# A transformer tower on one core: the second layer's feed-forward output product as three float16 products of split operands

## The chip, the cores and the metric

The kernel runs on one NeuronCore of one Trainium2 chip. The metric is the device time of one execution in microseconds (us); lower is better. The engines that matter below are TensorE (PE in the profile, its weight loads PEld), VectorE (DVE), ScalarE (ACT), GpSimd (POOL) and the DMA queue that SyncE (SP) feeds.

## The reference

A batch of 32 sequences of 375 tokens (every second of 750, in segments), width 192, passes through a segment softmax, a gated linear attention, a mixture of 8 experts with a shared expert, then a second layer: a quantised 12-head attention with an integer approximation of softmax, and a feed-forward block. Only the last block's second product is changed:

```python
h = jax.nn.gelu(jnp.einsum('td,hd->th', xt, in_weight) + in_bias, approximate=False)   # 192 -> 768
out = jnp.einsum('th,ho->to', h, out_weight)                                           # 768 -> 192
```

## The kernel before, in words

The program is four stages with a barrier between them: the first layer (to about 1050 us), the routed experts (to about 1435 us), a pass that adds the expert outputs and takes the norm statistics, and the second layer (from about 1600 us to the end). There is no scheduler: each engine's instruction list is written out by hand, and semaphores (`Signal`; `nth(b, k)` is the count after the k-th event of batch b) tie them together. Every engine works strictly in its own order.

The second layer is software-pipelined over the batches. The function `step(b, ...)` exists once on each engine. It walks through 9 slots `s` of 4 places `k`, 36 places in all. At each place PE issues one matmul of shifted scores of batch b (`shifted_scores`, L1901, read by ACT in `weights`, L2089) and one of plain scores of batch b+1 (`scores`, L1879, read by DVE's row maximum in `maxima`, L2197). Each of the two has two PSUM banks, so the scores of a place wait for the maximum of two places before:

```python
if n >= 2 or not first:
    pe.wait_ge(max_ready.sem, max_ready.nth(b, n - 1))
```

Between these places stand the other parts: the weighted sum of values (`weigh_values`, L1915), the projections of queries and keys of batch b+2 (`queries_keys`, L1853 to L1855), the values of batch b+1 (`values`, L1862 to L1864), and of older batches f = b-1 and e = b-2: `project_out(f)` (L1923, slots 2 and 3), the norm (`norm_statistics`, `normalise` on DVE, `norm_transposes` on PE at slot 5, L1930), `ffn_in(f, i)` for six blocks i of 128 hidden features (L338, slots 6 to 8), and `ffn_out(e, t)` for three token tiles t at slot 1, 3 and 4 (place 3). `ffn_out(e, t)` is the changed product: six float32 matmuls of 128x128 by 128x192, added in PSUM, each of which the trace shows as two. DVE's `add_ffn` (L2256) takes each result away.

ACT's `gelu(f, i)` (L2102) writes the six hidden blocks as float32 into `act6`, which is the buffers `hid` and `att`. POOL's part of a step is: `maxima_parts(b, 1)` (five small operations from L1782, which feed `maxima_rows` at slot 2), `add_bias`, three splits of the queries and keys of batch b+2 into float16 parts (L1771 a conversion, L1773 a subtraction), `deviation`, `statistics`, and `maxima_parts(b+1, 0)`.

The tail of the second layer runs the same step without new batches: step 31 has no scores, step 32 has only the end of batch 31's attention, its `ffn_in`, and batch 30's `ffn_out`; step 33 only `ffn_out(31, t)`.

The weights of the product, `wout1`, 576 KB, are loaded in the first stage by SP, after the first chunks of the other weights.

Of the kernel before, what the change touches and what calls it, by code (L numbers as in the profile page):

```python
# [5 lines left out]
ALU = mybir.AluOpType  # L6
# [11 lines left out]
P = 128  # L18
# [92 lines left out]
def tower(nc, x, w_a, w_b, we_a, we_b, w_down_e, wq_a, wq_b, w_down0, w_out1, w_o, consts, params, out):  # L111
# [15 lines left out]
    with ctx:  # L127
# [25 lines left out]
        wout1 = sb("wout1", [P, HT1, D])  # L153
# [113 lines left out]
        act6 = [hid[:, j, :] for j in range(3)] + [att[:, j, :] for j in range(3)]  # L267
# [101 lines left out]
        s_const = sig("const_landed", 3 * 16)  # L369
        s_weights = sig("weights_landed", 3 * 16)  # L370
# [3 lines left out]
        s_prep = sig("prepared", 22)  # L374

        with nc.Block() as block:
            @block.sync
            def _(sp):
                sp.dma_start(cst[:], consts).then_inc(s_const.sem, 16)
                sp.dma_start(par[:], params).then_inc(s_const.sem, 16)  # L380
                sp.dma_start(wo[:], w_o).then_inc(s_const.sem, 16)
                sp.wait_ge(s_const.sem, s_const.nth(0))

            @block.vector
            def _(dve):
                dve.wait_ge(s_const.sem, s_const.nth(0))
                nc.vector.tensor_copy(id16[:], ident).then_inc(s_prep.sem, 1)
                nc.vector.tensor_tensor(ahead[:], mask, ident, ALU.subtract).then_inc(s_prep.sem, 1)
                nc.vector.tensor_scalar(neg_bf[:], par[:, V_BF:V_BF + 1], -1.0, None, ALU.mult).then_inc(s_prep.sem, 1)
                nc.vector.tensor_scalar(neg_sg[:], par[:, V_SG:V_SG + 1], -1.0, None, ALU.mult).then_inc(s_prep.sem, 1)  # L390
                nc.vector.tensor_copy(filled[:], cst[:, K_CAP:K_CAP + E0]).then_inc(s_prep.sem, 1)
                nc.vector.memset(absmax[:], 0.0).then_inc(s_prep.sem, 1)
                nc.vector.memset(everyone[:], 1.0).then_inc(s_prep.sem, 1)
                nc.vector.memset(largest[:], 0.0).then_inc(s_prep.sem, 1)
                for p in range(2):
                    nc.vector.tensor_scalar(mark[p][:, :, :, 0], cst[:, K_OWN:K_OWN + 2 * NT].rearrange("p (t i) -> p t i", i=2),
                                            float(2 * N * (p - 2)), None, ALU.add).then_inc(s_prep.sem, 1)
# [3 lines left out]
                last.then_inc(s_prep.sem, 1)  # L401
                nc.vector.memset(nobody[:, :, :, 1], 0.0).then_inc(s_prep.sem, 1)

            @block.gpsimd
            def _(pool):
                for padded in (xs, xsT_b, qd, kd, hnT_b):
                    nc.gpsimd.memset(padded[:], 0.0).then_inc(s_prep.sem, 1)
                nc.gpsimd.memset(ones[:], 1.0).then_inc(s_prep.sem, 1)
                nc.gpsimd.memset(nothing[:], 0.0).then_inc(s_prep.sem, 1)
                nc.gpsimd.memset(neghalf[:], -0.5).then_inc(s_prep.sem, 1)  # L410
                nc.gpsimd.memset(prob[:], 0.0).then_inc(s_prep.sem, 1)
                nc.gpsimd.memset(vals[:, :, D:D + 1], 1.0).then_inc(s_prep.sem, 1)
# [4 lines left out]
        xsTa_ready = sig("xsTa_ready")  # L417
        xsTb_ready = sig("xsTb_ready")
# [8 lines left out]
        ln_stat = [sig(n, 2) for n in ("ln0_stat", "ln1_stat", "ln2_stat")]  # L427
        ln_rstd = [sig(n, 2) for n in ("ln0_rstd", "ln1_rstd", "ln2_rstd")]
# [22 lines left out]
        hnTa_ready = sig("hnTa_ready")  # L451
        hnTb_ready = sig("hnTb_ready")
# [41 lines left out]
        with nc.Block() as block:  # L494
            @block.sync
            def _(sp):
# [54 lines left out]
                sp.dma_start(wout1[:], w_out1).then_inc(s_weights.sem, 16)  # L551
# [29 lines left out]
            def _(pool):  # L581
# [14 lines left out]
                def front_rstd(b, n):  # L596
                    pool.wait_ge(ln_stat[n].sem, ln_stat[n].nth(b))
                    stand(pool)
                    nc.gpsimd.tensor_scalar(vars_[n][:], mvs[n][:, :, 1], 1e-5, None, ALU.add).then_inc(ln_rstd[n].sem, 1)
                    pool.wait_ge(ln_rstd[n].sem, ln_rstd[n].nth(b, 1))  # L600
                    nc.gpsimd.tensor_tensor(rstds[n][:], vars_[n][:], neghalf[:], ALU.pow).then_inc(ln_rstd[n].sem, 1)
# [53 lines left out]
            def _(pe):  # L655
# [18 lines left out]
                def segment_scores(q):  # L674
                    pe.wait_ge(xsTa_ready.sem, xsTa_ready.nth(q))
                    pe.wait_ge(xsTb_ready.sem, xsTb_ready.nth(q))
# [57 lines left out]
                def project_out(l):  # L734
                    pe.wait_ge(hnTa_ready.sem, hnTa_ready.nth(l))
                    pe.wait_ge(hnTb_ready.sem, hnTb_ready.nth(l))
# [110 lines left out]
            def _(act):  # L847
# [5 lines left out]
                def copy_segments(q):  # L853
                    act.wait_ge(xsT_psum.sem, xsT_psum.nth(q, 1))
                    nc.scalar.activation(xsT_a[:], F[0][:, 0:N], ACT.Copy).then_inc(xsTa_ready.sem, 1)
# [45 lines left out]
                def scale_and_shift(l):  # L901
                    act.wait_ge(xnT_psum[1].sem, xnT_psum[1].nth(l, 1))
                    nc.scalar.activation(hnT_a[:], L[0][:, 0:N], ACT.Identity, scale=par[:, V_GA:V_GA + 1],
                                         bias=par[:, V_BA:V_BA + 1]).then_inc(hnTa_ready.sem, 1)
# [59 lines left out]
            def _(dve):  # L964
# [9 lines left out]
                def statistics(b, n, src):  # L974
                    for t in range(NT):
                        last = nc.vector.bn_stats(sts[n][:, t, :], src[:, t, :])
                    last.then_inc(ln_stat[n].sem, 1)

                def aggregate(b, n):
                    dve.wait_ge(ln_stat[n].sem, ln_stat[n].nth(b, 1))  # L980
# [3 lines left out]
                    last.then_inc(ln_stat[n].sem, 1)  # L984

                def normalise(b, n, src, dst):
                    dve.wait_ge(ln_rstd[n].sem, ln_rstd[n].nth(b))
# [12 lines left out]
                def copy_segments(q):  # L1000
                    dve.wait_ge(xsT_psum.sem, xsT_psum.nth(q, 2))
                    nc.vector.tensor_copy(xsT_b[0:HALF], F[1][0:HALF, 0:N]).then_inc(xsTb_ready.sem, 1)
# [67 lines left out]
                def scale_and_shift(l):  # L1070
                    dve.wait_ge(xnT_psum[1].sem, xnT_psum[1].nth(l, 2))
                    nc.vector.tensor_scalar(hnT_b[0:HALF], L[1][0:HALF, 0:N], par[0:HALF, V_GB:V_GB + 1],
                                            par[0:HALF, V_BB:V_BB + 1], ALU.mult, ALU.add).then_inc(hnTb_ready.sem, 1)
# [170 lines left out]
        y_sent = [sig("y_even_sent", 64), sig("y_odd_sent", 64)]  # L1244
        NPAIR = NTILE // 2

        with nc.Block() as block:
            @block.sync
            def _(sp):
# [14 lines left out]

                sp.wait_ge(table_step.sem, table_step.nth(0))
# [82 lines left out]
            def _(act):  # L1348
# [16 lines left out]

                silus(0, 0)
# [15 lines left out]
            def _(dve):  # L1382
# [65 lines left out]
                with dve.Fori(1, NPAIR) as k:  # L1448
                    k = Batch(k)
                    hidden(k, 0)  # L1450
                    hidden(k, 1)

# [188 lines left out]
        gelu_ready = sig("gelu_ready", HT1)  # L1641
        out_done = sig("out_done", NT)
# [13 lines left out]
        with nc.Block() as block:  # L1656
# [97 lines left out]
            def _(pool):  # L1754
# [48 lines left out]

                def step(b, attn, nxt, n2, n3, f):
# [11 lines left out]
                    if nxt:  # L1816
                        maxima_parts(b + 1, 0)

# [21 lines left out]
            def _(pe):  # L1840
# [229 lines left out]
            def _(act):  # L2070
# [27 lines left out]
                def gelu(f, i, q, e):  # L2098
# [3 lines left out]
                    nc.scalar.activation(act6[i], Q[q], ACT.Gelu,  # L2102
# [328 lines left out]
```

## Time and profile before

| what | value |
|---|---|
| median of 3 runs | 2884.92 us (2884.64 to 2887.78) |
| the profiled execution | 2884.62 us |
| its span, first to last instruction | 2882.8 us |
| PE busy | 2490.1 us (86%) |
| DVE busy | 2036.1 us (71%) |
| ACT busy | 1406.9 us (49%) |
| POOL busy | 1222.2 us (42%) |
| 2200 to 2300 us (second layer): PE, DVE, ACT, POOL busy | 96.38, 83.39, 67.69, 23.58 us |

The profiled execution takes 1.8 us more than its span, and lies 0.3 us under the median. [...]

### The profile page before, as it was taken

Reading aid. Unit: us, or ns where it says so; the run is one execution under the profiler, and the core shown is the slowest. Engines: PE = TensorE matmul, PEld = TensorE weight load, DVE = VectorE, ACT = ScalarE, POOL = GpSimd, SP = SyncE. Lnnn points to the kernel's source line nnn. Section 1 sums busy time; section 2 is a strip of 40 time slices with the busy share of each in tenths; the row PEclk is TensorE's granted clock in tenths of the full one; section 3 lists DMA queues with packets and bytes.
Section 4 is the critical chain, followed back from the end, with each engine's and each line's share of the span. In section 5 each row is a group of like instructions: output and inputs, shape, how many; then the busy total and the mean of one; then the engine's idle time right before and its main releaser. Section 6 shows DMA issues by size and latency. Waiting matters only on the chain. (4 is left out here: it accounts for less than half of the span.)

```text
span 2882.8 us, 61511 instructions
## 1 busy us (share of the span) xinstructions
PE 2490.1 (86%) x17032; PEld 1620.7 (56%) x17033; DVE 2036.1 (71%) x5676; ACT 1406.9 (49%) x2863; POOL 1222.2 (42%) x1873
## 2 busy tenths in 40 slices
PE   4699999999999958999700289999999999999998
PEld 3578888878888735767500025554444444554545
DVE  4678888888888733333278478888888888888873
ACT  3334444444444313444323066666666666666664
POOL 1356666566666634666667222222222222222210
PEclk9799999999999979999855589999999999999999
DMA  3233232322323224555388222222222222222210
GB/s 123 76 118 88 72 88 70 82 82 74 89 71 89 68 84 121 135 132 138 99 266 258 62 64 76 73 68 74 75 75 71 72 70 71 73 73 71 75 47 18
DMA packets 338909, 261.61 MB, mean 91 GB/s; under 512 B 166848, under 2 KB 300000, under 8 KB 338720
## 3 DMA queue, kind: packets, MB, share of 16 engines
q1 hardware_dynamic: 312736, 219.75, 28.6%
q0 software_dynamic: 26112, 41.13, 4.4%
q8 instruction: 28, 0.46, 0.1%
q14 instruction: 33, 0.27, 0.0%
HBM read 105.46 MB, written 123.83 MB: 80 GB/s over the span
## 5 line engine op out<-in xcount | busy, mean ns | idle before, releaser
L2089 ACT ACTIVATE big<-ps,cst 128x384 int32<-128x384 f32 x1152 | 603.6, 577 | 265.7 <-PE ps L1901 263.3
L2197 DVE TENSOR_REDUCE negmax<-ps 128x1 f32<-128x384 f32 x1152 | 582.4, 547 | 123.7 <-PE ps L1879 119.9
L338 PE MATMUL ps<-ffx,wa_hi 128*128 128x384 f16 x1152 | 377.2, 328 | 8.2 <-DVE h L1152 5.9
L1782 POOL TENSOR_SCALAR nmf<-negmax 128x24 f32<-128x24 f32 x64 | 17.0, 266 | 579.1 <-DVE negmax L2197 579.1
L1915 PE MATMUL ps<-big 128*32 128x384 f32 x2304 | 246.4, 500 | 0.4 <-ACT big L2089 0.4
L918 ACT ACTIVATE silu<-ps 128x384 f32<-128x384 f32 x192 | 94.3, 491 | 252.8 <-PE ps L338 252.5
L782 PE MATMUL ps<-wdown,gu 128*128 128x192 f32 x1152 | 203.7, 328 | 1.8 <-DVE pos_odd L1123 1.1
L1441 DVE TENSOR_TENSOR gu<-ps,stacks 128x512 f32<-128x512 f32 x56 | 58.8, 1051 | 199.3 <-PE ps L1319 199.3
L338 PEld LDWEIGHTS ps<-ffx,wa_hi 128*128 128x128 f16 x1152 | 112.3, 97 | 145.8 <-issue 81.0
L782 PEld LDWEIGHTS ps<-wdown,gu 128*128 128x128 f32 x1152 | 189.8, 191 | 2.4 <-issue 1.2
L338 PE MATMUL ps<-ffx,wb_lo 128*128 128x384 f16 x576 | 188.2, 327 | 0.0
L338 PE MATMUL ps<-ffx,wb_hi 128*128 128x384 f16 x576 | 188.1, 326 | 0.0
L338 PE MATMUL ps<-ffx,wa_lo 128*128 128x384 f16 x576 | 187.9, 326 | 0.0
L1879 PE MATMUL ps<-stacks 48*128 48x384 f16 x576 | 166.4, 342 | 20.0 <-DMA stacks<-parts_scratch 13.4
L1845 PE MATMUL ps<-id,qnat 128*128 128x128 f16 x192 | 17.2, 229 | 183.0 <-DVE qnat L2181 182.7
L1901 PE MATMUL ps<-stacks 64*128 64x384 f16 x576 | 158.9, 331 | 17.4 <-ACT big L2089 12.2
L1901 PE MATMUL ps<-gu 64*128 64x384 f16 x576 | 157.3, 331 | 14.6 <-ACT big L2089 13.8
L1879 PE MATMUL ps<-gu 48*128 48x384 f16 x576 | 160.3, 332 | 0.6 <-DVE negmax L2197 0.6
L1331 PE MATMUL ps<-wdown_e,gu 128*128 x896 | 154.9, 326 | 2.4 <-issue 2.4
L1331 PEld LDWEIGHTS ps<-wdown_e,gu 128*128 128x128 f32 x896 | 148.6, 190 | 10.6 <-issue 2.7
L1298 POOL DMA_INDIRECT routed_y_scratch<-hid,owner_even x112 | 108.4, 968 | 62.9 <-issue 27.5
L1144 DVE TENSOR_TENSOR gu<-ps,silu 128x384 f32<-128x384 f32 x192 | 106.3, 553 | 40.3 <-ACT silu L918 26.7
(350 smaller groups left out, 6222.8 us busy)
## 6 DMA issues: line engine op xcount, KB each, us to landing
big<-routed_y_scratch SPq DMA_DIRECT2D x32, 576.0 KB, 4.9
h_scratch<-h SPq DMA_DIRECT2D x48, 288.0 KB, 4.4
h2r<-h_scratch SPq DMA_DIRECT2D x32, 288.0 KB, 4.2
base_scratch<-h SPq DMA_DIRECT2D x32, 288.0 KB
big<-base_scratch SPq DMA_DIRECT2D x32, 288.0 KB, 3.0
h_even<-h_scratch SPq DMA_DIRECT2D x32, 288.0 KB, 2.8
parts_scratch<-decay SPq DMA_DIRECT2D x96, 96.0 KB, 1.7
parts_scratch<-qk_min SPq DMA_DIRECT2D x192, 48.0 KB, 2.0
```

What stands on the lines that cost most here:

```text
L338: last = nc.tensor.matmul(out_, w, a, start=i == 0, stop=i == len(terms) - 1)
L782: last = nc.tensor.matmul(D3[:, t, 0:D], gu[:, j, cols(t)], wdown0[:, j, :], start=j == 0, stop=j == HS0 - 1)
L918: nc.scalar.activation(silu[:, i % 2, :], G[i % 2][:, 0:N], ACT.Silu).then_inc(silu_ready.sem, 1)
L1144: nc.vector.tensor_tensor(gu[:, i, :], U[i % 2][:, 0:N], silu[:, i % 2, :], ALU.mult).then_inc(hid_ready.sem, 1)
L1298: nc.gpsimd.indirect_dma_start(yt_dram[:, :], to, y_tile[p][:, c, :], None).then_inc(y_sent[p].sem, 16)
L1331: last = nc.tensor.matmul(Y4[:, t, 0:D], h_tile[p][j][:, cols(t)], wdown_e[:, bass.ds(e + j, 1), :], start=j == 0, stop=j == 1)
L1441: nc.vector.tensor_tensor(fourth(h_tile[p][0]), by_token(UT[p]), by_token(s_tile[p][0]), ALU.mult).then_inc(hid1_ready.sem, 1)
L1879: nc.tensor.matmul(S[n % 2], st_[r, h // 2, cols(s % NT)], st_[r, NG + h // 2, :], start=True, stop=True).then_inc(s_psum.sem, 1)
L1901: nc.tensor.matmul(T[n % 2], st_[r, NG + h // 2, cols(s % NT)], st_[r, h // 2, :], start=True, stop=True).then_inc(sT_psum.sem, 1)
L1915: last = nc.tensor.matmul(ct[k * 32:k * 32 + 32], v1[par_][m][:, at:at + 2 * DH], pT[(4 * s + k) % 12].bitcast(F32), start=m == 0, stop=m ...
L2089: nc.scalar.activation(pT[n % 12], T[n % 2], ACT.Relu, scale=LOG2E * BITS, bias=cst[:, K_QSC:K_QSC + 1]).then_inc(p_ready.sem, 1)
L2197: nc.vector.tensor_reduce(negmax[:, s % NT, h % 2, h // 2:h // 2 + 1], S[n % 2], AX.X, ALU.max, negate=True).then_inc(max_ready.sem, 1)
```

## The change

The product is computed from float16 parts: hidden = hi + lo and weight = hi + lo, and hi·hi + hi·lo + lo·hi takes the place of the float32 product (lo·lo is left out). The weights are split once, the hidden blocks in each step.

```diff
-        wout1 = sb("wout1", [P, HT1, D])
+        wout_hi, wout_lo = (sb(n, [P, HT1, D], F16) for n in ("wout_hi", "wout_lo"))
...
-        act6 = [hid[:, j, :] for j in range(3)] + [att[:, j, :] for j in range(3)]
+        act_hl = [w[:, j, :].bitcast(F16) for w in (hid, att) for j in range(3)]
+        act_hi = [w[:, 0:N] for w in act_hl]
+        act_lo = [w[:, N:2 * N] for w in act_hl]
+        flat_down0 = wdown0[:].rearrange("p a n -> p (a n)")
+        gelu_out = [flat_down0[:, i * N:(i + 1) * N] for i in range(3)]
...
-                sp.dma_start(wout1[:], w_out1).then_inc(s_weights.sem, 16)
...
+                for k in range(2):
+                    sp.dma_start(wout_raw[k], wout_part(w_out1, k)).then_inc(wout_landed.sem, 16)
...
+                act.wait_ge(wout_landed.sem, wout_landed.nth(0))
+                for k in range(2):
+                    nc.scalar.activation(wout_part(wout_hi, k), wout_raw[k], ACT.Copy).then_inc(wout_split.sem, 1)
...
+                def split_hidden(f, i):
+                    pool.wait_ge(gelu_ready.sem, gelu_ready.nth(f, i + 1))
+                    stand(pool)
+                    nc.gpsimd.tensor_copy(act_hi[i], gelu_out[i % 3]).then_inc(act_split.sem, 1)
+                    pool.wait_ge(act_split.sem, act_split.nth(f, 2 * i + 1))
+                    nc.gpsimd.tensor_tensor(act_lo[i], gelu_out[i % 3], act_hi[i], ALU.subtract).then_inc(act_split.sem, 1)
...
+                    if f is not None:
+                        for i in range(HT1):
+                            split_hidden(f, i)
...
                 def ffn_out(e, t, q):
+                    if t == 0:
+                        pe.wait_ge(act_split.sem, act_split.nth(e))
                     for j in range(HT1):
-                        last = nc.tensor.matmul(Q[q][:, 0:D], act6[j][:, cols(t)], wout1[:, j, :],
-                                                start=j == 0, stop=j == HT1 - 1)
+                        hi, lo = act_hi[j][:, cols(t)], act_lo[j][:, cols(t)]
+                        nc.tensor.matmul(Q[q][:, 0:D], hi, wout_hi[:, j, :], start=j == 0, stop=False)
+                        nc.tensor.matmul(Q[q][:, 0:D], hi, wout_lo[:, j, :], start=False, stop=False)
+                        last = nc.tensor.matmul(Q[q][:, 0:D], lo, wout_hi[:, j, :], start=False, stop=j == HT1 - 1)
...
+                    if i >= 3:
+                        act.wait_ge(act_split.sem, act_split.nth(f, 2 * (i - 2)))
-                    nc.scalar.activation(act6[i], Q[q], ACT.Gelu,
+                    nc.scalar.activation(gelu_out[i % 3], Q[q], ACT.Gelu,
```

The weights are now loaded at the start of the experts' stage, where ACT converts them (two operations of 576 columns) ahead of its first `silus`; DVE subtracts (two more) behind its last `hidden`. Six pairs of semaphores are also joined into one each (for instance `xsTa_ready` and `xsTb_ready`), which frees names for the new ones.

On PE, `ffn_out(e, 0)` stands behind the third projection of queries and keys, before the next place's scores (`stacks` and `gu` are the operands of the scores, `qT` those of the projection). Before the change:

```order
L1855 MATMUL ps<-qT,qb_hl 128x384
L1982 REGISTER_ALU
L1946 MATMUL ps<-wout,hid 128x192 x3
L1946 MATMUL ps<-wout,att 128x192 x3
L1900 REGISTER_ALU
L1901 MATMUL ps<-stacks 128x384
```

And now (the first six of its 18 matmuls):

```order
L1879 MATMUL ps<-qT,qb_hl 128x384
L2010 REGISTER_ALU
L1970 ISA
L1973 MATMUL ps<-wout_hi,hid 128x192
L1974 MATMUL ps<-wout_lo,hid 128x192
L1975 MATMUL ps<-wout_hi,hid 128x192
L1973 MATMUL ps<-wout_hi,hid 128x192
L1974 MATMUL ps<-wout_lo,hid 128x192
L1975 MATMUL ps<-wout_hi,hid 128x192
```

Nothing moved on PE; six float32 matmuls became 18 in float16, behind one new wait for POOL's splits.

On POOL, at the end of a step behind `maxima_parts(b+1, 0)` (whose last operation writes `nm_a`), where the step ended before, there are now twelve operations, of which these are the first five; the buffer `wdown` here holds ACT's float32 result:

```order
L1808 TENSOR_TENSOR nm_a<-nmr,nm_a 128x6x4
L1819 ISA
L1821 CAST hid<-wdown 128x384
L1822 ISA
L1823 TENSOR_TENSOR hid<-wdown,hid 128x384
L1819 REGISTER_ALU
L1821 CAST hid<-wdown 128x384
L1822 REGISTER_ALU
L1823 TENSOR_TENSOR hid<-wdown,hid 128x384
L1819 REGISTER_ALU
L1821 CAST hid<-wdown 128x384
```

The next step's `maxima_parts(b, 1)`, `add_bias` and splits stand behind them.

## Rows read from the trace of the kernel before

**Rows 1.** The page, chain that ended last: share of the span by line.

```profile
PE ps L1915 8%; PE ps L1946 7%; PE ps L1901 7%; PE ps L338 6%; PE ps L1923 4%; PE ps L1879 3%; ACT big L2089 1%; PE ps L1853 1%; ACT qT L2073 1%; DVE negmax L2197 1%; PE ps L1930 1%; PE ps L1855 1%; PE ps L1854 1%; PE ps L1845 1%; DVE xn L2169 0%
```

**Rows 2.** Timeline of PE, slots 1 to 2: start us, us, engine, line, operands, count.

```profile
2227.69 1.14 PE L1946 MATMUL ps<-wout,hid 128*128 128x192 f32 x6
...
2229.74 0.33 PE L1901 MATMUL ps<-gu 64*128 64x384 f16 x1
```

**Rows 3.** Timeline of PE, slots 4 to 5, float16 matmuls of 192 columns.

```profile
2243.19 0.25 PE L1862 MATMUL ps<-qa_hi,qT 128*128 128x192 f16 x1
2243.27 0.25 PE L1863 MATMUL ps<-qa_lo,qT 128*128 128x192 f16 x1
...
2243.53 0.33 PE L1901 MATMUL ps<-gu 64*128 64x384 f16 x1
```

**Rows 4.** Timeline of PE, slots 3 to 5 of the same step.

```profile
2236.61 1.24 PE L1946 MATMUL ps<-wout,hid 128*128 128x192 f32 x6
...
2238.76 0.33 PE L1879 MATMUL ps<-stacks 48*128 48x384 f16 x1
...
2238.98 0.33 PE L1879 MATMUL ps<-stacks 48*128 48x384 f16 x1
...
2244.83 0.54 PE L1930 MATMUL ps<-cst,xn 128*128 128x128 f32 x3
```

**Rows 5.** Timeline of DVE, the same slots; in brackets idle time and what ended it.

```profile
2236.28 0.36 DVE L2224 TENSOR_TENSOR h<-ps,h 128x192 f32<-128x192 f32 x1 [0.81 <-PE ps L1923]
...
2237.93 0.99 DVE L2197 TENSOR_REDUCE negmax<-ps 128x1 f32<-128x384 f32 x2
...
2244.30 0.41 DVE L2187 SCALAR_TENSOR_TENSOR big<-ps,qscale,par 128x192 f32<-128x192 f32 x1
```

**Rows 6.** Timeline of POOL, from slot 8 of a step to slot 2.

```profile
2221.59 0.25 POOL L1782 TENSOR_SCALAR nmf<-negmax 128x12 f32<-128x12 f32 x1 [10.18 <-DVE negmax L2197]
...
2227.73 0.50 POOL L1771 CAST qk_min<-silu 128x384 f16<-128x384 f32 x1 [0.44 <-ACT silu L2080]
2228.31 0.92 POOL L1773 TENSOR_TENSOR qk_min<-silu,qk_min 128x384 f16<-128x384 f32 x1
```

**Rows 7.** Timeline of ACT: second and last gelu, and a query projection.

```profile
2213.84 0.58 ACT L2102 ACTIVATE hid<-ps,par 128x384 f32<-128x384 f32 x1 [0.36 <-PE ps L338]
...
2221.38 0.59 ACT L2102 ACTIVATE att<-ps,par 128x384 f32<-128x384 f32 x1
...
2226.86 0.67 ACT L2080 ACTIVATE silu<-ps,par,qscale 128x384 f32<-128x384 f32 x1 [0.38 <-PE ps L1855]
```

**Rows 8.** Timeline of all engines, step 31, a DVE and a POOL operation together.

```profile
2819.93 1.41 POOL L1764 TENSOR_TENSOR h<-h,par 128x576 f32<-128x576 f32 x1
...
2820.57 0.99 DVE L2212 TENSOR_TENSOR qd<-qd,sinv 128x192 f32<-128x192 f32 x1
```

**Rows 9.** Timeline of DVE, slots 7 and 8.

```profile
2215.41 0.35 DVE L2212 TENSOR_TENSOR qd<-qd,sinv 128x192 f32<-128x192 f32 x1
...
2217.48 0.45 DVE L2177 TENSOR_SCALAR xn<-xn 128x576 f32<-128x576 f32 x1
```

**Rows 10.** Timeline of PE, slot 0 of the next step, second place.

```profile
2221.63 0.33 PE L1879 MATMUL ps<-stacks 48*128 48x384 f16 x1
```

**Rows 11.** Timeline of the tail: first gelu of batch 31, its product's first tile.

```profile
2866.42 0.58 ACT L2102 ACTIVATE hid<-ps,par 128x384 f32<-128x384 f32 x1 [1.96 <-PE ps L338]
...
2872.17 1.21 PE L1946 MATMUL ps<-wout,hid 128*128 128x192 f32 x6 [0.76 <-ACT att L2102]
```

**Rows 12.** PE by stretches: window, its length, PE busy (count), granted clock, DMA share, GB/s.

```profile
1422.00:1423.00 1.00, 0.67 (x5) 1.00 0.06 23
...
1426.00:1427.00 1.00, 0.00 (x0) 0.50 0.23 83
```

**Rows 13.** Timeline of ACT, first stage and experts' stage.

```profile
20.05 1.16 ACT L851 ACTIVATE wa_hi<-gu 128x1152 f16<-128x1152 f32 x1 [0.65 <-DMA gu<-w_b]
...
1093.02 0.60 ACT L1353 ACTIVATE stacks<-ps 128x512 f32<-128x512 f32 x1 [35.43 <-PE ps L1319]
```

More of the change, by code:

```diff
@@ L367, in staged @@
             return at[:, k * wide:k * wide + chunks[n][k][1].shape[1]]
-        s_const = sig("const_landed", 3 * 16)
-        s_weights = sig("weights_landed", 3 * 16)
+        s_const = sig("weights_landed", 3 * 16)
+        s_weights = Signal(s_const.sem, 2 * 16, 3 * 16)
         s_stage = [sig("staged_even", 32), sig("staged_odd", 32)]
@@ L400, in _ @@
                                                    None, ALU.add)
-                last.then_inc(s_prep.sem, 1)
-                nc.vector.memset(nobody[:, :, :, 1], 0.0).then_inc(s_prep.sem, 1)
+                last.then_inc(passed, 1)
+                nc.vector.memset(nobody[:, :, :, 1], 0.0).then_inc(passed, 1)
             @block.gpsimd
@@ L406, in _ @@
                 for padded in (xs, xsT_b, qd, kd, hnT_b):
[L407 to L412, printed above, removed]
+                    nc.gpsimd.memset(padded[:], 0.0).then_inc(passed, 1)
+                nc.gpsimd.memset(ones[:], 1.0).then_inc(passed, 1)
+                nc.gpsimd.memset(nothing[:], 0.0).then_inc(passed, 1)
+                nc.gpsimd.memset(neghalf[:], -0.5).then_inc(passed, 1)
+                nc.gpsimd.memset(prob[:], 0.0).then_inc(passed, 1)
+                nc.gpsimd.memset(vals[:, :, D:D + 1], 1.0).then_inc(passed, 1)
         x_landed = sig("x_landed", 32)
         xsT_psum = sig("xsT_psum", 2)
-        xsTa_ready = sig("xsTa_ready")
-        xsTb_ready = sig("xsTb_ready")
+        xsT_ready = sig("xsT_ready", 2)
         scores0 = sig("scores0")
@@ L426, in tower @@
         h1_ready = sig("h1_ready")
-        ln_stat = [sig(n, 2) for n in ("ln0_stat", "ln1_stat", "ln2_stat")]
-        ln_rstd = [sig(n, 2) for n in ("ln0_rstd", "ln1_rstd", "ln2_rstd")]
+        ln_step = [sig(n, 4) for n in ("ln0_step", "ln1_step", "ln2_step")]
         xn_ready = [sig(n) for n in ("xn0_ready", "xn1_ready", "xn2_ready")]
@@ L450, in tower @@
         hn_step = sig("hn_step", 3)
-        hnTa_ready = sig("hnTa_ready")
-        hnTb_ready = sig("hnTb_ready")
+        hnT_ready = sig("hnT_ready", 2)
         wo_psum = sig("wo_psum")
@@ L734, in project_out @@
                 def project_out(l):
[L735 to L736 removed]
+                    pe.wait_ge(hnT_ready.sem, hnT_ready.nth(l))
                     for t in range(NT):
@@ L854, in copy_segments @@
                     act.wait_ge(xsT_psum.sem, xsT_psum.nth(q, 1))
-                    nc.scalar.activation(xsT_a[:], F[0][:, 0:N], ACT.Copy).then_inc(xsTa_ready.sem, 1)
+                    nc.scalar.activation(xsT_a[:], F[0][:, 0:N], ACT.Copy).then_inc(xsT_ready.sem, 1)
                 def segment_exp(s):
@@ L976, in statistics @@
                         last = nc.vector.bn_stats(sts[n][:, t, :], src[:, t, :])
-                    last.then_inc(ln_stat[n].sem, 1)
+                    last.then_inc(ln_step[n].sem, 1)
                 def aggregate(b, n):
-                    dve.wait_ge(ln_stat[n].sem, ln_stat[n].nth(b, 1))
+                    dve.wait_ge(ln_step[n].sem, ln_step[n].nth(b, 1))
                     stand(dve)
@@ L983, in aggregate @@
                         last = nc.vector.bn_aggr(mvs[n][:, t, :], sts[n][:, t, :])
-                    last.then_inc(ln_stat[n].sem, 1)
+                    last.then_inc(ln_step[n].sem, 1)
                 def normalise(b, n, src, dst):
-                    dve.wait_ge(ln_rstd[n].sem, ln_rstd[n].nth(b))
+                    dve.wait_ge(ln_step[n].sem, ln_step[n].nth(b))
                     for t in range(NT):
@@ L1244, in tower, with wout_part @@
         y_sent = [sig("y_even_sent", 64), sig("y_odd_sent", 64)]
+        wout_landed = sig("wout_landed", 2 * 16)
+        wout_split = sig("wout_split", 2 * 2)
+        wout_raw = [w[:].rearrange("p t n -> p (t n)") for w in (hn, xn)]
         NPAIR = NTILE // 2
+        def wout_part(w, k):
+            return w[:, 3 * k:3 * k + 3, :].rearrange("p a n -> p (a n)")
         with nc.Block() as block:
@@ L1451, in _ @@
                     hidden(k, 1)
+                dve.wait_ge(wout_split.sem, wout_split.nth(0, 2))
+                for k in range(2):
+                    nc.vector.tensor_tensor(wout_part(wout_lo, k), wout_raw[k], wout_part(wout_hi, k),
+                                            ALU.subtract).then_inc(wout_split.sem, 1)
         y_landed = [sig("y_even_landed", 16), sig("y_odd_landed", 16)]
@@ L1641, in tower @@
         gelu_ready = sig("gelu_ready", HT1)
+        act_split = sig("act_split", 2 * HT1)
         out_done = sig("out_done", NT)
```

36 lines of the change are left out of this document (17 added, 19 removed).

## The prediction

> **What bounds the kernel now.** I read the chain of waits first. It gives the changed product, L1946, 7% of the span, all as PE time [rows 1], so a faster product looks like a direct gain. But the chain names one engine per moment and does not say how far behind the next one is. So I read PE's timeline of one step of the second layer against DVE's. In slots 0 to 2 PE sets the pace: DVE is idle again and again until PE delivers, the last time for 0.81 us at 2236.28 [rows 5]. From there it is the other way round. The end of `project_out` at 2236.28 hands DVE a block of work (residual, statistics, two queued row maxima, the inverse of the context, normalisation, values) that runs without an idle gap to the scaling of the values, which ends at 2244.30 + 0.41 = 2244.71 [rows 5]. PE's `norm_transposes` need that and start at 2244.83 [rows 4]. Inside the block the same is seen: DVE's maxima of slot 3, places 2 and 3, run from 2237.93 to 2238.92 [rows 5], and the scores that wait for the second of them start at 2238.98 [rows 4], 0.06 us later. The reader is to see that two of the three groups of the changed product, those at slots 3 and 4, lie inside this DVE block, and one, at slot 1, before it.
>
> **The product itself.** Now: the group at slot 1 starts at 2227.69 and the next matmul at 2229.74, 2.05 us [rows 2]; the one at slot 3, behind a float16 matmul of the scores, takes 2238.76 - 2236.61 = 2.15 us [rows 4]. After: 18 float16 matmuls of 128x192. The values are that shape, with a stationary operand of their own each time, and follow at 0.08 us; two of them and the gap to the next scores take 2243.53 - 2243.27 = 0.26 us, so about 0.083 each and 0.10 for the gap [rows 3]. That makes 18 x 0.083 + 0.10 = 1.59 us. The gain is 0.46 us at slot 1 and 0.56 us at each of the other two, 1.58 us a step.
>
> **What of it reaches the end of a step.** Slot 1: all 0.46 us. DVE's idle time of 0.81 us before 2236.28 is larger than that, so its block starts 0.46 us earlier with PE. Slot 3: the scores of slot 4, place 1, still wait for the maximum that ends 2.64 us after the block's start, where PE had 0.06 us to give. Nothing. Slot 4: `norm_transposes` still wait for the values, 8.43 us after the block's start. Nothing. The bounds are 0 and the whole 1.12 us; I take 0, since DVE has no gap into which an earlier result could go. This holds for the 29 steps in which scores of a next batch stand (products of batches 0 to 28).
>
> **POOL's new work.** One conversion and one subtraction of 128x384 are on POOL already: 0.50 us, and 2228.31 + 0.92 - 2227.73 = 1.50 us for the pair with the gap [rows 6]. The first starts 0.20 us after ACT's result (2226.86 + 0.67 = 2227.53 against 2227.73) [rows 6, 7]. Gelus two to six come in 2221.38 - 2213.84 = 7.54 us, 1.9 us apart [rows 7], so POOL keeps up and finishes the last split at 2221.97 + 0.20 + 1.50 = 2223.7. That lies in an idle stretch of 10.18 us that ended at 2221.59 [rows 6]. Behind it are queued `maxima_parts`, `add_bias` and the splits of queries and keys, 2 us late at first; their waits on ACT's results (0.44 us before the row at 2227.73, and more ahead of it) take most of it up. The product waits for the splits at 2227.69 [rows 2]: 4 us of cover. ACT's fourth gelu waits for the first split, three gelus before: also covered. I cost all this at nothing; without the cover each us would go straight to PE.
>
> **What POOL does to DVE.** In step 31 POOL's addition runs from 2819.93 to 2821.34, and DVE's L2212, two operands in SBUF, begun at 2820.57, takes 0.99 us [rows 8] instead of the 0.35 us it takes with POOL quiet [rows 9]: it ends 0.22 us after POOL. The new splits now meet such operations in slots 7 and 8. The second split's subtraction would run from 2213.84 + 0.58 + 0.20 + 0.58 = 2215.20 to 2216.12 and hold L2212 of 2215.41 to 2216.34, 0.58 us late; the third likewise holds L2177 of 2217.48 for up to 0.9 us [rows 7, 9]. DVE has idle time of its own in slot 8 to absorb part; what is late next is the maximum needed by the scores at 2221.63 [rows 10]. I get 0.05 to 0.15 us there. The bounds are 0 and 0.9 us; I take 0.10.
>
> [...]
>
> **The tail.** Step 31 (batch 29): no scores, DVE is free, all three groups count: -1.6 us. Step 32 (batch 30): -1.6 us, but the product follows the last gelu at once, so one pair of POOL, 1.5 us, stands open: 0. Step 33 (batch 31): gelus now come faster than POOL splits. The first ends at 2866.42 + 0.58 = 2867.00; six pairs end at 2867.20 + 9.0 = 2876.2, where the product started at 2872.17 [rows 11]: +4.0; three groups: -1.6. PE is then idle for about 5 us. [...] Together +3.4.
>
> **The rest.** The weights' load leaves the first stage, where ACT waits 0.65 us for another piece of weights [rows 13]: between 0 and -0.65, I take -0.3. In the experts' stage ACT waits 35.43 us before its first `silus` [rows 13]; a load and two conversions fit. DVE's two subtractions stand behind its last work there, while POOL still sends rows. Joined semaphores: 0.
>
> **Sum.** 29 x (-0.46 + 0.10) = -10.4; -1.6; 0; +3.4; -0.3: -8.9 us. From the profiled 2884.62 us that is 2875.7, and with the median 0.3 us above it, 2876 us.
>
> **The rivals.**
> Likeliest, 0.57: as above, only slot 1 counts. With the lock at 0 to 0.25 us and the tail at 0 to +5: 2870 to 2882.
> First rival, 0.12: the DVE block does move up. For it speaks that PE has other work waiting there (its own busy share is 96%) and that the chain gives L1946 to PE; against it the 0.06 us at 2238.98. All three groups: 29 x (1.58 - 0.10) = 42.9, with the rest 2843 us; with half of it, about 2859.
> Second rival, 0.21: POOL's holds on DVE reach PE, at 0.35 to 0.5 us a step. For it: DVE has only small gaps in slots 6 and 7. Against: PE's waits for DVE there lie mostly before the first split. 29 x (-0.46 + 0.45) = 0, with the rest 2886 us.
> Third rival, other side, 0.10: POOL becomes late for the product. The last five splits must be done by 2227.69; from the end of the second gelu, 2214.62 with the 0.20 us, that allows 2.6 us a pair. If DVE's operations hold POOL as POOL holds DVE, and the pair takes 2.8 us instead of 1.5, the product starts 1.0 us late in each step: 29 x (1.0 - 0.36) = +18.6, slower: about 2905 us. It decides from 2.6 us a pair. Below that, nothing is seen.
>
> **How the numbers follow.** A measurement of this kernel tells a change from about 0.2%, 5.8 us, so faster is below 2879.2 and slower above 2890.7. Faster: 0.45 of the likeliest's 0.57 and all of the first rival, 0.57. Same: the other 0.12 and the second rival, 0.33. Slower: 0.10. The range 2858 to 2887 holds the likeliest, the second rival and the milder half of the first; it leaves out about 0.16.
>
> **What would show it.** Per step: the product at slot 1 takes 1.6 us; PE waits on DVE at slot 4 and at `norm_transposes` about 0.5 us each more than before; a batch takes 0.35 us less. L2212 or L2177 in slots 7 and 8 is longer than 0.35 and 0.45 us. POOL's pairs take 1.5 us, the last ends 4 us before the product. In the tail ACT's last gelu is followed by a PE gap of 4 to 5 us. I am wrong if DVE shows idle time inside its block (first rival), if scores of slots 7 to 0 wait longer for maxima (second), or if the product waits for a split (third).

## The result: slower by 1%, and the profile after

The kernel after takes 2912.88 us (median of 4 runs, 2912.19 to 2918.66), the kernel before 2885.19 us (4 runs beside it, 2884.64 to 2887.78): a ratio of 1.0099, 95% interval 1.0086 to 1.0111. It is 27.7 us slower, where 8.9 us less was forecast. The profiled execution of after has a span of 2910.2 us; before had 2882.8.

The chain of waits after, by line, read against [rows 1]:

```profile
PE ps L1939 5%; DVE negmax L2227 5%; PE ps L1925 4%; PE ps L1947 4%; PE ps L342 4%; PE ps L1903 2%; DVE big L2217 1%; PE ps L1877 1%; DVE xn L2271 1%; DVE st L2260 1%; DVE qd L2236 1%; DVE xn L2199 1%; DVE qd L2242 1%; PE ps L1973 1%; ACT big L2117 1%
```

The product (now L1973 to L1975) has left the head of the chain. In its place stands `negmax`, the row maxima on DVE, L2227 now (L2197 before), with 5% where it had 1%. That is not yet a cause. To find the place, I took the start of one operation that stands once in every step, GpSimd's first scaling of the maxima (`nmf`, 24 columns). Rows 14 to 17 of its 32 in the kernel after:

```profile
2142.20 0.28 POOL L1796 TENSOR_SCALAR nmf<-negmax 128x24 f32<-128x24 f32 x1 [7.53 <-DVE negmax L2227]
2179.35 0.28 POOL L1796 TENSOR_SCALAR nmf<-negmax 128x24 f32<-128x24 f32 x1 [7.59 <-DVE negmax L2227]
2220.46 0.28 POOL L1796 TENSOR_SCALAR nmf<-negmax 128x24 f32<-128x24 f32 x1 [7.53 <-DVE negmax L2227]
2257.61 0.28 POOL L1796 TENSOR_SCALAR nmf<-negmax 128x24 f32<-128x24 f32 x1 [7.59 <-DVE negmax L2227]
```

The steps take 37.15, 41.11 and 37.15 us. Before they took 37.53 and 37.47 in turn. So one step in two is 0.38 us shorter, near the forecast's 0.36, and the other is 1.4 to 3.9 us longer: twelve steps of 38.9 to 41.4 us, every one at a place where the loop over two batches goes round (it has 13 rounds, and goes back 12 times). The three parts of the difference, with the last `nmf` at 2831.44 (before: 2807.37) and the first at 1653.66 (before: 1657.11):

| stretch, us | before | after | difference |
|---|---|---|---|
| start of the program to the first `nmf` | 1657.1 | 1653.7 | -3.4 |
| first to last `nmf`, 31 steps | 1150.3 | 1177.8 | +27.5 |
| last `nmf` to the end | 75.4 | 78.8 | +3.3 |

What happens where the loop goes round, on DVE:

```profile
2190.14 1.00 DVE L2227 TENSOR_REDUCE negmax<-ps 128x1 f32<-128x384 f32 x2
2194.12 2.18 DVE L2227 TENSOR_REDUCE negmax<-ps 128x1 f32<-128x384 f32 x4 [2.98 <-issue]
```

and on PE, the row that waited for it:

```profile
2194.73 0.50 PE L1903 MATMUL ps<-gu 48*128 48x384 f16 x1 [1.58 <-DVE negmax L2227]
```

```profile
DVE negmax L2227 <- issue: 37.7, 12, 3.4
```

The queue that carries the engines' instructions points at the reason. Its row before (packets, MB, share), and after:

```profile
q14 instruction: 33, 0.27, 0.0%
```

```profile
q14 instruction: 93, 0.76, 0.1%
```

Sixty packets more of 8.2 KB, five for each of the twelve waits. I read this as the loop's instructions being fetched anew each time round, which the experiments test. Why it is five packets each time stays open.

The wait has a second price. PE by stretches around the same wait (window, its length, PE busy (count), granted clock, DMA share, GB/s):

```profile
2192.00:2193.00 1.00, 1.00 (x15) 1.00 0.54 140
2193.00:2194.00 1.00, 0.15 (x1) 1.00 0.04 10
2194.00:2195.00 1.00, 0.27 (x1) 0.74 0.03 8
2195.00:2196.00 1.00, 1.00 (x5) 0.50 0.00 0
...
2201.00:2202.00 1.00, 1.00 (x10) 0.85 0.36 118
2202.00:2203.00 1.00, 1.00 (x14) 1.00 0.00 0
```

PE idles for 1.58 us, its granted clock falls from 1.00 to 0.50, and stays there for some 7 us of work after the maxima have come. So it does at four of the twelve waits; at six others it is at 0.50 for about 3.5 us, and comes to it up to 2 us later. At the remaining two, at 2041.42 and 2505.62, it stayed at 1.00:

```profile
2041.00:2042.00 1.00, 0.00 (x0) 1.00 0.00 0
2042.00:2043.00 1.00, 0.97 (x5) 1.00 0.02 8
2043.00:2044.00 1.00, 1.00 (x11) 1.00 0.00 0
```

How many matmuls start in a us depends on their shapes: with the clock at 1.00 one of 384 columns is followed after 0.16 us (2238.34 to 2238.50), one of 192 after 0.08 us (2238.75 to 2238.83), and at 0.50 one of 192 after 0.16 us (2903.10 to 2903.26). Their own rows are longer, 0.33 and 0.25 us at 1.00, so the busy share is near 1.00 at either clock and does not tell the pace. Stretches of much the same work are to be compared by their counts: the six windows from 2195 to 2201 hold 38 of them, the six from 2042 to 2048, where the clock stayed up, 63. Those two steps took 38.89 and 38.90 us, 1.8 over a step without a wait (37.06, shown below), though the waits themselves were the longest (3.45 us); the six with the short fall took 39.8 to 40.3, the four with the long one 41.1 to 41.4. So the fetch alone costs 1.8 us and the fall of the clock 0.9 to 2.5 more; over the twelve, an estimate from these steps, some 22 us and some 16. What decides whether the clock falls, and for how long, the runs don't show: a wait of 2.98 us brought it down and one of 3.45 did not.

### The profile page after: what moved, and what is told of

It is laid out like the page before. It is cut to its first block and busy times, and to the rows that moved or that the text cites. A ratio compares the mean times of both kernels' runs of the same rounds, so it can differ in the third digit from the quotient of the medians.

```text
span 2910.2 us, 63718 instructions
## 1 busy us (share of the span) xinstructions
PE 2485.8 (85%) x17608; PEld 1586.1 (55%) x17609; DVE 2070.5 (71%) x5678; ACT 1409.6 (48%) x2865; POOL 1496.7 (51%) x2257
## 5 line engine op out<-in xcount | busy, mean ns | idle before, releaser
L2227 DVE TENSOR_REDUCE negmax<-ps 128x1 f32<-128x384 f32 x1152 | 580.4, 545 | 136.3 <-PE ps L1903 96.1
L1939 PE MATMUL ps<-big 128*32 128x384 f32 x2304 | 252.7, 511 | 0.4 <-ACT big L2117 0.4
L1903 PE MATMUL ps<-gu 48*128 48x384 f16 x576 | 171.0, 345 | 21.6 <-DVE negmax L2227 21.4
L1925 PE MATMUL ps<-stacks 64*128 64x384 f16 x576 | 167.2, 342 | 17.2 <-ACT big L2117 12.1
L2132 ACT ACTIVATE wdown<-ps,par 128x384 f32<-128x384 f32 x192 | 111.8, 582 | 93.3 <-PE ps L342 92.8
L1304 POOL DMA_INDIRECT routed_y_scratch<-hid,owner_even x112 | 108.2, 966 | 62.9 <-issue 27.5
```

Source lines behind the costliest of these rows:

```text
L1304: nc.gpsimd.indirect_dma_start(yt_dram[:, :], to, y_tile[p][:, c, :], None).then_inc(y_sent[p].sem, 16)
L1903: nc.tensor.matmul(S[n % 2], st_[r, h // 2, cols(s % NT)], st_[r, NG + h // 2, :], start=True, stop=True).then_inc(s_psum.sem, 1)
L1925: nc.tensor.matmul(T[n % 2], st_[r, NG + h // 2, cols(s % NT)], st_[r, h // 2, :], start=True, stop=True).then_inc(sT_psum.sem, 1)
L1939: last = nc.tensor.matmul(ct[k * 32:k * 32 + 32], v1[par_][m][:, at:at + 2 * DH], pT[(4 * s + k) % 12].bitcast(F32), start=m == 0, stop=m ...
L2132: nc.scalar.activation(gelu_out[i % 3], Q[q], ACT.Gelu, bias=par[:, V_IN + i:V_IN + i + 1]).then_inc(gelu_ready.sem, 1)
L2227: nc.vector.tensor_reduce(negmax[:, s % NT, h % 2, h // 2:h // 2 + 1], S[n % 2], AX.X, ALU.max, negate=True).then_inc(max_ready.sem, 1)
```

## The experiments

Each experiment puts the named edit into one of the two kernels, on top of padding where the text says so. "Padding" is a number of bare semaphore increments on VectorE, in the experts' stage, where it idles, of the kind that the kernel already uses. What it changes is where VectorE's later instructions stand in their list. That list, counted in the programs as built:

```
VectorE's instructions          before   after
first layer's loop, start          322     322
first layer's loop, length         277     284   (7 more register operations: joined signals)
experts' stage                              +2   (the two subtractions for wout_lo)
second layer's loop, start        1305    1314
second layer's loop, length        276     276
```

**Padding the changed kernel, and the kernel before.** First edit, in the kernel after; second edit, in the kernel before:

```diff
                     nc.vector.tensor_tensor(wout_part(wout_lo, k), wout_raw[k], wout_part(wout_hi, k),
                                             ALU.subtract).then_inc(wout_split.sem, 1)
+                for _ in range(24):
+                    stand(dve)
```

```diff
                     hidden(k, 0)
                     hidden(k, 1)
+                for _ in range(9):
+                    stand(dve)
```

> The changed kernel with 24 more VectorE instructions (bare semaphore increments, which nothing waits for) behind its last subtraction in the experts' stage, where VectorE then idles. Nothing of the second layer changes except that its VectorE loop stands 24 places later in VectorE's instruction list (place 1338 in place of 1314). Theory A (VectorE's instructions are not there when its loop branches back, because the loop lies over one more block of fetched instructions than before): the 12 long steps go, every step of the loop takes 37.15 us, the instruction queue falls from 93 packets to about 33, and the time is 2912.9 less about 37 = 2873 to 2877 us. Rival B (the 3 us in front of negmax are a hold by GpSimd's new work or a semaphore that the splits delay, and only look like waiting for issue): nothing changes, 2912 us and 12 waits. Rival C (TensorE's clock falls by itself, from the thinner float16 products, and the wait is its follower): nothing changes either, 2912 us.

> The kernel before, with float32 product and all, and 9 more VectorE instructions (bare semaphore increments) behind VectorE's loop of the experts' stage, so that its second-layer loop starts at place 1314 of the list, as in the changed kernel. Theory A: the same 12 stalls of about 3 us with the same fall of the granted clock appear in a kernel that has none of the change: 2885 + 12 x about 3 = 2915 to 2922 us. Rivals B and C (GpSimd's splits, the float16 products): no change, 2885 us.

The padded kernel after: 2873.65 us, 0.9957 of the kernel before (0.9943 to 0.9971; before 2885.67 us on that chip). Its list of waits has no line of `negmax` for issue, and its steps are 37.15 and 37.06 us throughout; rows 16 to 18 of its 32 `nmf`:

```profile
2201.88 0.28 POOL L1798 TENSOR_SCALAR nmf<-negmax 128x24 f32<-128x24 f32 x1 [7.53 <-DVE negmax L2229]
2239.03 0.28 POOL L1798 TENSOR_SCALAR nmf<-negmax 128x24 f32<-128x24 f32 x1 [7.58 <-DVE negmax L2229]
2276.09 0.28 POOL L1798 TENSOR_SCALAR nmf<-negmax 128x24 f32<-128x24 f32 x1 [7.53 <-DVE negmax L2229]
```

The padded kernel before: 2915.0 us, 1.0098 (1.0081 to 1.0115), with nothing of the change in it. Its line in the list of waits and its instruction queue:

```profile
DVE negmax L2199 <- issue: 39.7, 12, 3.7
```

```profile
q14 instruction: 93, 0.76, 0.1%
```

Theory A (the loop's instructions are fetched again at its end) holds in both directions: with the loop at place 1314 either kernel has twelve waits and 93 packets, at 1305 and 1338 there is no such wait and there are 33 packets. Rival B (a hold by GpSimd or a late semaphore) and rival C (the clock falls by itself) fall: 24 instructions that do nothing take 39 us away (2912.88 and 2873.65), and 9 that do nothing add 29 us to a kernel without the change.

**How far the place has to move.** The same padding, 128 and 152 instructions in place of 24:

> The changed kernel with 128 such instructions. Theory A with blocks of 128 instructions as the unit that counts: the loop lies over as many blocks as without them, 12 stalls, about 2912 us. Theory A with blocks of 256: the loop's start is half a block further, it fits again, no stalls, 2873 to 2877 us. Rivals B and C: 2912 us. Read with the first of these runs: if that is fast and this one slow, the unit is 128; if both are fast, 256.

> The changed kernel with 152 = 24 + 128 more VectorE instructions, the loop at place 1466. If stalls return with a period of 128 instructions in the loop's place (1305 and 1338 without them, 1314 and 1442 with), this one has none: 2873 us. Rival: any place far enough down the list stalls, and the fast places are few; then 12 stalls, about 2911 us.

With 128: 2909.13 us, 1.008 (1.006 to 1.0099), the twelve waits again, and 95 packets on the instruction queue:

```profile
DVE negmax L2229 <- issue: 37.4, 12, 3.5
```

With 152: 2877.5 us, 0.9957 (0.9942 to 0.9972), no waits, 34 packets. The loop's start and what it does:

| start of the loop in VectorE's list | 1305 | 1314 | 1338 | 1442 | 1466 |
|---|---|---|---|---|---|
| waits at the loop's end | 0 | 12 | 0 | 12 | 0 |
| packets on the instruction queue | 33 | 93 | 33 | 95 | 34 |

A shift by 128 keeps the behaviour, with waits (1314, 1442) and without (1338, 1466). By the expectation of the run with 128 instructions, blocks of 256 would have given it no waits, and it had twelve. Beyond that the five places settle little: a period of 128 fits them, and so does one of 64. How many instructions a packet holds, and from which place on the waits begin, was not measured, and why a loop of 276 instructions is fetched again from one place and not from another was not shown.

**One part of the change, and all of it but the product.** In the kernel before, the load of `wout1` moved to the experts' stage, where ACT's first `silus` now wait for it (two signals of the start share a semaphore for that); and in the kernel after, the float32 product put back, splits and all, with 26 instructions of padding:

```diff
-                sp.dma_start(wout1[:], w_out1).then_inc(s_weights.sem, 16)
...
+                sp.dma_start(wout1[:], w_out1).then_inc(wout_landed.sem, 16)
                 sp.wait_ge(table_step.sem, table_step.nth(0))
```

```diff
...
-                        nc.tensor.matmul(Q[q][:, 0:D], hi, wout_hi[:, j, :], start=j == 0, stop=False)
-                        nc.tensor.matmul(Q[q][:, 0:D], hi, wout_lo[:, j, :], start=False, stop=False)
-                        last = nc.tensor.matmul(Q[q][:, 0:D], lo, wout_hi[:, j, :], start=False, stop=j == HT1 - 1)
+                        last = nc.tensor.matmul(Q[q][:, 0:D], act6[j][:, cols(t)], wout1[:, j, :],
+                                                start=j == 0, stop=j == HT1 - 1)
...
```

> The kernel before with one part of the change alone: the load of wout1 (590 KB) is taken out of the first layer's start and issued at the experts' stage, where the changed kernel loads it; the product stays float32, nothing else moves (two signals of the start share a semaphore to free one for it). The changed kernel began its second layer 3.4 to 4 us earlier than the kernel before. Theory D (the load held the first layer's start and its early steps): the second layer begins 2.5 to 4 us earlier, 2881 to 2883 us. Rival E (the joined signals and their shorter chains of waits give it): under 0.5 us, 2885 us.

> The changed kernel with the float32 product put back (gelus into the six float32 buffers, one matmul a pair, no splits on GpSimd), but the later load, the joined signals and their shorter waits kept, and 26 more VectorE instructions, so that VectorE's loop of the second layer starts at place 1338. Steps of 37.50 us and a tail of 75.4 as in the kernel before; what is left of a difference is the first layer's. If the joined signals gain about 2.5 us there: 2882 to 2883 where the kernel before has 2885. Rival: the second layer's earlier start (3 us in one profile of the change) was only the scatter between chips: equal to the kernel before within 1 us.

The load alone: 2884.61 us, 0.9993 (0.9983 to 1.0002), not to be told from nothing. All but the product: 2884.27 us, 0.9984 (0.9975 to 0.9993; before 2888.76 us), some 4.5 us less, with 2 to 7 us in the interval. Its steps are the old 37.54 and 37.47 us and its tail 75.4, so this comes from ahead of the second layer. A single profile can't size it: over the eleven profiles in which the first layer's code is that of the kernel after, the experts' stage began anywhere between 1047.8 and 1057.3 us (before: 1056.3). The padded kernel once more, on the same chip:

> The changed kernel with the 24 more VectorE instructions once more, as the control of this call: 0.9957 of the kernel before on another chip; 12.5 us under it here too. Against the run with all but the product, on the same chip, it is what the product alone is worth without the stalls: 28 steps of 0.40 us, less 2.3 us of tail, some 9 us.

It took 2879.5 us, 0.9964 (0.9951 to 0.9978): 9.3 us under the kernel before where 12.5 were expected, and 4.8 us under the kernel with all but the product where 9 were. Its steps gave what was forecast (37.15 and 37.08), but one of them took 38.03 for a reason that I did not find, and its tail was 79.0 us, 3.6 longer than with the float32 product.

**What of TensorE's saving counts.** The third product left out in tiles 1 and 2, or in tile 0, both with 24 instructions of padding:

```diff
...
-                        last = nc.tensor.matmul(Q[q][:, 0:D], lo, wout_hi[:, j, :], start=False, stop=j == HT1 - 1)
+                        if t == 0:
+                            last = nc.tensor.matmul(Q[q][:, 0:D], lo, wout_hi[:, j, :], start=False, stop=j == HT1 - 1)
```

(`t > 0` in the other.)

> The changed kernel with the 24 more VectorE instructions, and without the third product (the activation's low part by the weight's high part) in token tiles 1 and 2, the groups at slots 3 and 4; 12 products in place of 18 there, 0.5 us less TensorE work in each. The result lacks that correction in two tiles of three. The prediction's step: what TensorE saves at slots 3 and 4 is lost in front of the scores, which wait for VectorE's block. Steps stay at 37.06 to 37.16 us (37.10 mean, within 0.03), the time within 1 us of the padded kernel's 2873.7. Rival: they count like slot 1's, 0.5 to 1.0 us less a step, 2844 to 2859 us.

> The changed kernel with the 24 more VectorE instructions, and without the third product in token tile 0, the group at slot 1 (the result lacks that correction in one tile of three). The prediction's step: only this group's time counts. It is 6 matmuls of 0.083 us shorter: 0.5 us less a step if TensorE bounds all of that stretch, 37.10 to 36.60, 2873.7 - 15 = 2859 us. Rival (VectorE has by then become the bound there too): under 0.2 us a step, 2868 to 2874 us.

| third product | steps, us | ratio to before |
|---|---|---|
| in all tiles | 37.15 and 37.06 | 0.9957 |
| not in tiles 1 and 2 | 37.15 and 37.09 | 0.9963 (0.9948 to 0.9977) |
| not in tile 0 | 36.66 and 36.59 | 0.9910 (0.9894 to 0.9927) |

Twelve matmuls less at slots 3 and 4 are worth nothing. Six less at slot 1 are worth 0.48 us a step, nearly all of their 0.50 (6 x 0.083).

**What GpSimd's holds cost.** No subtraction on GpSimd, in the padded kernel; the third product takes the high part in place of the low one, so TensorE's work stays the same:

```diff
-                    nc.gpsimd.tensor_copy(act_hi[i], gelu_out[i % 3]).then_inc(act_split.sem, 1)
-                    pool.wait_ge(act_split.sem, act_split.nth(f, 2 * i + 1))
-                    nc.gpsimd.tensor_tensor(act_lo[i], gelu_out[i % 3], act_hi[i], ALU.subtract).then_inc(act_split.sem, 1)
+                    nc.gpsimd.tensor_copy(act_hi[i], gelu_out[i % 3]).then_inc(act_split.sem, 2)
...
```

> The changed kernel with the 24 more VectorE instructions, and without GpSimd's subtraction; the third product takes the high part in place of the low one, so TensorE's work is the same in number and shape, and the low part's share of the result is wrong. Six times 0.91 us of GpSimd less in a step, and with it what its holds on VectorE cost. The prediction's step: the holds cost 0.10 us a step, 37.10 to 37.00, and the tail is about 4 us shorter: 2873.7 - 3 - 4 = 2867 us. Rival 2 of the prediction (holds reach TensorE in full, several times 0.5 us a step): 36.5 or less, under 2856 us.

2871.44 us, 0.9935 (0.9918 to 0.9951). The multiplication in slot 7, held in the kernel after while GpSimd subtracts (first fence), is not held here (second fence):

```profile
2225.91 0.91 POOL L1823 TENSOR_TENSOR hid<-wdown,hid 128x384 f16<-128x384 f32 x1
2226.16 0.88 DVE L2242 TENSOR_TENSOR qd<-qd,sinv 128x192 f32<-128x192 f32 x1
```

```profile
2211.10 0.35 DVE L2242 TENSOR_TENSOR qd<-qd,sinv 128x192 f32<-128x192 f32 x1
```

Yet the steps stay at 37.16 and 37.08 us. The hold is real, 0.53 us here, and costs the repeated step nothing. One step differs: the last before the tail took 35.46 us in the padded kernel and 34.67 here, where the kernel before had 35.15. So there GpSimd's subtractions do cost 0.8 us; whether by their holds or by their own time was not examined. The tail, from the last `nmf` to the end, fell to 72.3 us.

**The tail.** In the last batch VectorE makes both parts of the gelus, in the padded kernel:

```diff
+                    if b == B:
+                        for i in range(HT1):
+                            split_hidden(b - 1, i)
```

(a `split_hidden` for VectorE with the same two operations; GpSimd leaves out its own in that step).

> The changed kernel with the 24 more VectorE instructions, and in the last batch VectorE, idle for 13.8 us there, makes both parts of the gelus in place of GpSimd (cast and subtraction). GpSimd's backlog behind the last gelu (it ended 3.0 us after the gelu's end, and held that gelu itself by 0.4) goes: a pair on VectorE is taken as 0.9 us beside gelus 0.83 us apart, so the last product starts about 1.2 us after the last gelu's end: 2.5 us less, and nothing else moves. 2871 us against 2873.7, and from the last regular step to the end 76 us in place of 77.7 to 78.8.

> The kernel with the padding and with the last batch's splits on VectorE, beside its control on the same chip: from the last regular step to the end it took 73.65 us against 77.7, so 4 us less than the control, 16 us under the kernel before (0.9943).

2874.86 us, 0.9945 (0.9928 to 0.9961), and on another chip 2873.19 us, 0.9942 (0.9929 to 0.9956), beside 2879.5 us for the control. From the last `nmf` to the end it took 73.6 us both times, where the control took 77.7 and 79.0. This is the fastest version with the whole product: 15.6 us under the kernel before on the same chip. The tail after, and then in this version:

```profile
2889.26 0.58 ACT L2132 ACTIVATE wdown<-ps,par 128x384 f32<-128x384 f32 x1 [1.96 <-PE ps L342]
...
2897.78 0.91 POOL L1823 TENSOR_TENSOR att<-wdown,att 128x384 f16<-128x384 f32 x1
...
2898.84 0.32 PE L1973 MATMUL ps<-wout_hi,hid 128*128 128x192 f16 x1 [4.59 <-POOL att L1823]
```

```profile
2852.62 0.58 ACT L2134 ACTIVATE wdown<-ps,par 128x384 f32<-128x384 f32 x1 [1.96 <-PE ps L342]
...
2858.76 0.56 DVE L2344 TENSOR_TENSOR att<-wdown,att 128x384 f16<-128x384 f32 x1
2859.47 0.24 PE L1975 MATMUL ps<-wout_hi,hid 128*128 128x192 f16 x1 [1.87 <-DVE att L2344]
```

From the first gelu to the product 9.58 us fell to 6.85. That much I had expected; what came on top of it is the clock. PE waited 4.59 us after; the first two of its three last groups ran at 0.50 (first row), the third at 1.00 again (second row). Here it waited 1.87 us and all three ran at 1.00 (third):

```profile
2899.00:2900.00 1.00, 1.00 (x8) 0.50 0.00 0
...
2906.00:2907.00 1.00, 1.00 (x14) 1.00 0.00 0
```

```profile
2859.50:2860.50 1.00, 1.00 (x13) 1.00 0.00 0
```

From the product's start to the end it is 11.4 us with the fall of the clock and 8.9 without. In all seven profiles with a wait of 4.3 to 4.6 us there the clock fell ahead of the product or within its first group; in the three with a wait of 1.4 to 1.9 us it did not. But it can fall in the tail without the change: in the kernel before with the later load alone it was at 0.50 from 2864.2 to about 2871, in the product ahead of the gelus, and from the last `nmf` to the end that kernel took 78.3 us, where the kernel before took 75.4. Of a difference of 3 us between the tails of two single profiles, the clock alone can be the cause.

## Why the prediction was wrong, step by step

- **What bounds the kernel: right.** The group at slot 3 still hands over to scores that wait for DVE's maxima, and the block on DVE runs from 2209.53 to 2217.56 + 0.41 = 2217.97, 8.44 us where it was 8.43 [rows 5]. (It is not quite without a gap: in both kernels DVE stands 0.15 us ahead of the aggregation of its statistics, waiting for its own result.) Ahead of PE's `norm_transposes`, where PE's timeline has no wait before, it now stands 0.34 us for the end of that block, where 0.5 was forecast:

```profile
2218.03 0.55 PE L1954 MATMUL ps<-cst,xn 128*128 128x128 f32 x3 [0.34 <-DVE big L2217]
```

- **Slot 1: right in place, a little too large.** Forecast 1.59 us for the group, measured 1.58:

```profile
2201.49 0.25 PE L1973 MATMUL ps<-wout_hi,hid 128*128 128x192 f16 x1
...
2203.07 0.33 PE L1925 MATMUL ps<-stacks 64*128 64x384 f16 x1
```

- **Slots 3 and 4 worth nothing: right**, shown by leaving out the third product there.
- **The "lock", GpSimd's holds on VectorE, at 0.10 us a step: too high.** It is 0.00 in the repeated step: without the subtractions the steps are 37.16 and 37.08 us, with them 37.15 and 37.06. That step came to 37.50 - 37.10 = 0.40 us, where 0.36 was forecast; the too high hold hid that 0.06 of the 0.46 at slot 1 did not arrive, and where they went stays open. 28 steps gained this, not 29: the last before the tail was 0.30 us longer (35.45 against 35.15).
- **The tail at +1.8 (-1.6 in step 31, 0 in step 32, +3.4 in step 33): measured +3.3.** From the last `nmf` to the first gelu -1.2 (forecast -1.6), from there to the product +3.8 (forecast +4.0), from the product to the end +0.7 (forecast -1.6 for the groups and +1 for the clock, together -0.6). No run shows the +1 for the clock. In its place they showed 11.36 us from the product to the end in the kernel after, where the granted clock was 0.50 from 2898 until past 2904, and 8.93 in the version where it stayed at 1.00 over the whole product: the fall cost 2.4 us. In the four other runs with the long wait and the whole product it was 10.31 to 11.59 us, so 1.4 to 2.7 over the 8.93.
- **The start at -0.3:** the runs give about -4.5 (-2 to -7) for all that is not the product, and the load alone, on which I had put it, can't be told from nothing. The joined signals remain as a possible source; they were not tried alone.
- **"Joined semaphores: 0": this is the step that failed.** I costed them, and VectorE's two subtractions, as operations that take time or wait. They take none. But they are 9 more instructions ahead of the second layer's loop in VectorE's list, and this moves the loop from place 1305 to 1314, at which it is fetched again each time round (93 packets in place of 33). The price is 1177.8 us for 31 steps where the padded kernel takes 1140.4: +37.3 us in twelve waits. Without those waits the time is near the forecast of 2876 us: 0.9957 to 0.9964 of the kernel before is 2873 to 2875 us. A part of that nearness is luck: on one chip the product alone was worth 4.8 us, where 8.6 were forecast for it (8.9 without the 0.3), and some 4.5 us came from ahead of the second layer, where 0.3 was.
- **The rivals:** none was what happened. The first (the DVE block moves up) is refuted by leaving matmuls out at slots 3 and 4. The second (holds reach PE) is refuted by leaving the subtraction out. The third (GpSimd late for the product) did not occur; its pairs take 1.4 to 1.7 us, and the last ends 4.0 us before the product (2233.56 + 0.92 = 2234.48 against 2238.50). The time came out on its side, even beyond its 2905 us, for another reason.

## What to carry to other kernels

When a change makes a kernel slower in one iteration of a loop and not in the other, look first at where the loop goes round: an engine that waits for "issue" there, together with more packets on an instruction queue, was here a loop whose instructions are fetched again each time. A few idle instructions ahead of the loop then tell in one run whether the change is slow or only its place is, and every comparison of two versions should be made with the loop at a good place in both. A faster product was worth here only what lay ahead of the next engine's full block (0.40 us a step, of 1.58 forecast for all three groups), and an engine that fed TensorE late in the tail cost twice, by the wait (4.59 us in place of 1.87) and by the clock that fell in it (2.4 us).

## What the runs showed of the hardware

- A VectorE loop of 276 instructions ran without waits for issue where it goes round when it started at place 1305, 1338 or 1466 of its list (33, 33 and 34 packets on the instruction queue in all). At 1314 there were 93 packets, sixty more of 8.2 KB, five each time round, and at 1442 there were 95. Each time round VectorE waited 3.0 to 3.7 us.
- Waits of nearly one length (3.0 to 3.7 us) cost 1.5 to 1.9 us where TensorE's granted clock stayed at 1.00 (5 of 36 waits, in three kernels) and 2.7 to 4.3 us where it fell to 0.50. PE had idled 1.6 to 2.1 us in all of them, and the length of that does not tell the ones from the others.
- With GpSimd subtracting, a VectorE multiplication of two operands in SBUF took 0.88 us instead of 0.35; leaving out all six subtractions of a step moved its time by no more than 0.02 us.
- Ahead of the second layer the same code began the experts' stage between 1047.8 and 1057.3 us in eleven profiles, and between 1050.3 and 1054.7 in the four on one chip. A difference of 3 us between two single profiles says nothing there.
